# A fused attention and LoRA-MoE layer on eight cores: the last two weight slabs taken tile by tile, and LN1 transposes woven into query units

## The diff under test

The last two slabs of base_W (16 groups) are no longer taken slab after slab: a list gives an order in which slab 7 follows slab 6 tile by tile, at a distance of two to three groups. So that both slabs are in SBUF, the last piece gets a buffer of its own, in the room of the router's weights. Each token tile is finished behind its own last group. `attn_T` and `ln2T` are laid out tile by tile; `ostage` grows from four quarters to sixteen, in the room of `ln2T` tiles that are done with, and `zst` moves out of the ring. In the LN1 stage the transposes of tiles 1 to 3 come ahead of the key/value group of the tile before; the first query unit comes before the fifth tile; the transposes of tiles 4 to 6 and 8 to 11 are put into query units at matmuls 0 and 16, those of tile 7 into a key/value group. Some loads at the start change their order, and the second early output group waits for the last query unit on its own.

```diff
+LAST = [(6, 0), (6, 1), (6, 2), (7, 0), (6, 3), (7, 1), (6, 4), (7, 2), (6, 5), (7, 3), (6, 6), (7, 4), (6, 7), (7, 5), (7, 6), (7, 7)]
+def place(n):
+    if n < 112:
+        return n // 8, n % 8
+    return 8 + LAST[n - 112][0], LAST[n - 112][1]
...
-    attn_T = sb("attn_T", (128, H, TOWN), BF16, RA)
-    ln2T = sb("ln2T", (128, KT, TOWN), BF16, RA)
+    attn_T = sb("attn_T", (128, NT, H, 128), BF16, RA)
+    ln2T = sb("ln2T", (128, NT, KT, 128), BF16, RA)
...
-    ostage = [sb(f"ostage_{i}", (128, 1024), F32, RING + 8192 + 4096 * i) for i in range(4)]
-    zst = [sb(f"zst_{i}", (128, 1024), BF16, RING + 8192 + 16384 + 2048 * i) for i in range(4)]
+    ostage = [sb(f"ostage_{i}", (128, 1024), F32, RA + 4096 * i) for i in range(2 * NT)]
+    zst = [sb(f"zst_{i}", (128, 1024), BF16, M1 + 15072 + 2048 * i) for i in range(4)]
+    piece_x = sb("piece_x", (128, 8, OC), BF16, M1 + 2272)
...
+        def stage(t, k):
+            if k < 2:
+                return ostage[2 * t + k]
+            return ostage[2 * max(t - 1, 0) + k - 2]
...
                 load_x(0)
+                load_x(1)
                 sync.dma_start(out=ck[0][:, :], in_=ck_l[0]).then_inc(s_ck[0], 16)
                 sync.dma_start(out=ck[1][:, :], in_=ck_l[1]).then_inc(s_ck[1], 16)
-                load_x(1)
...
-                    if i == 3:
+                    if i == 4:
                         sync.dma_start(out=cos_s[:, :], in_=cosT[:, :]).then_inc(s_rot, 16)
...
-                        i = (2, 4, 5, 6)[h]
+                        i = 2 + h
                         gpsimd.wait_ge(s_x[i % 3][1], 16 * (i // 3 + 1))
...
-                for g in range(64):
+                for g in range(63):
                     if 36 <= g < 39:
                         gpsimd.wait_ge(s_g, 65 + 2 * (g - 36))
                     load_piece(g)
+                    if g == 48:
+                        gpsimd.wait_ge(s_r, NT)
+                        gpsimd.dma_start(out=piece_x[:, :, :], in_=base_l[7, 3]).then_inc(s_wx, 16)
...
-                gpsimd.wait_ge(s_g, 120)
                 for t in range(NT):
                     gpsimd.wait_ge(s_sp0[t], 16)
...
+                def tile_with_query(i, U):
+                    for k in range(KT):
+                        if k in (0, 16):
+                            transposes(i, k // 8)
+                            transposes(i, k // 8 + 1)
+                        q_matmul(U, k)
+                def tile_with_kv(i):
+                    for k in range(KT):
+                        if k in (0, 16):
+                            transposes(i, k // 8)
+                            transposes(i, k // 8 + 1)
+                        kv_matmul(i - 1, k)
...
-                for i in range(NTX):
-                    transposes(i)
-                    if i >= 4:
-                        for k in range(KT):
-                            q_matmul(i - 4, k)
+                for g in range(4):
+                    transposes(0, g)
+                for i in range(1, 4):
+                    for g in range(4):
+                        transposes(i, g)
+                    kv(i - 1)
+                    if i >= 2:
+                        k_transpose(i - 2)
+                kv(3)
+                k_transpose(2)
+                for k in range(KT):
+                    q_matmul(0, k)
+                for i in range(4, 7):
+                    tile_with_query(i, i - 3)
+                    if i < 6:
+                        kv(i)
+                    k_transpose(i - 1)
+                tile_with_kv(7)
+                kv(7)
+                k_transpose(6)
+                for i in range(8, NTX):
+                    tile_with_query(i, i - 4)
                     kv(i)
-                    if i >= 1:
-                        k_transpose(i - 1)
+                    k_transpose(i - 1)
...
+                            if early % 30 == 0:
+                                tensor.wait_ge(s_qr, 63 + early // 30)
                             if early == 0:
-                                tensor.wait_ge(s_qr, 64)
...
-                for t in range(NT):
-                    p = t & 1
-                    evict(120 + t)
+                def finish(t):
...
-                        if t >= 1:
-                            scalar.wait_ge(s_os[k], 16 * t)
-                        scalar.activation(out=ostage[k][:, :], in_=proj[:, t, 1024 * k:1024 * k + 1024], func=AF.Identity, scale=rs[p][:, :], bias=cfin[p][:, :]).then_inc(s_fo, 1)
+                        if k >= 2 and t < 2:
+                            scalar.wait_ge(s_os[0][k - 2 if t == 0 else k], 16)
+                        elif k >= 2:
+                            scalar.wait_ge(s_os[t - 1][k - 2], 16)
+                        scalar.activation(out=stage(t, k)[:, :], in_=proj[:, t, 1024 * k:1024 * k + 1024], func=AF.Identity, scale=rs[p][:, :], bias=cfin[p][:, :]).then_inc(s_fo, 1)
+                for n in range(112, 128):
+                    s, t = place(n)
+                    evict(n)
+                    if s == 15:
+                        finish(t)
```

More of the change, by code:

```diff
@@ L212, in build_program @@
         s_zl = [sem(f"s_zl{i}") for i in range(4)]
-        s_os = [sem(f"s_os{i}") for i in range(4)]
+        s_os = [[sem(f"s_os{t}_{k}") for k in range(4)] for t in range(NT)]
+        s_wx = sem("s_wx")
         def ln1T_tile(k0, k1, i):
@@ L247, in _ @@
                     sync.wait_ge(s_bl, 8 * (h + 1))
-                    sync.dma_start_transpose(out=attn_T[:, h, :].rearrange("p (b r) -> p b r", b=NT), in_=bl[h & 1][:, :, :].rearrange("p b d -> p (b d)")).then_inc(s_at[h & 1], 16)
+                    sync.dma_start_transpose(out=attn_T[:, :, h, :], in_=bl[h & 1][:, :, :].rearrange("p b d -> p (b d)")).then_inc(s_at[h & 1], 16)
                 def load_xb(t, hf):
@@ L271, in _ @@
                         sync.wait_ge(s_add, 4 * t + k + 1)
-                        sync.dma_start(out=out_hbm[t * 128:(t + 1) * 128, 1024 * k:1024 * k + 1024], in_=ostage[k][:, :]).then_inc(s_os[k], 16)
-                for k in range(4):
-                    sync.wait_ge(s_os[k], 16 * NT)
+                        sync.dma_start(out=out_hbm[t * 128:(t + 1) * 128, 1024 * k:1024 * k + 1024], in_=stage(t, k)[:, :]).then_inc(s_os[t][k], 16)
+                for t in range(NT):
+                    for k in range(4):
+                        sync.wait_ge(s_os[t][k], 16)
             @block.gpsimd
@@ L335, in _, with transposes @@
             def _(tensor):
[L336 to L344, removed]
+                def transposes(i, g):
+                    G = 4 * i + g
+                    tensor.wait_ge(s_app, 2 * i + g // 2 + 1)
+                    if G >= 2:
+                        tensor.wait_ge(s_tpe, G - 1)
+                    for k in range(8):
+                        mm = tensor.transpose(psT[G & 1][:, k * 128:(k + 1) * 128], xt[:, (8 * g + k) * 128:(8 * g + k + 1) * 128], identB[:, :])
+                    mm.then_inc(s_tp, 1)
                 def q_matmul(U, k):
@@ L354, in q_matmul, with kv_matmul @@
                         mm.then_inc(s_q, 1)
+                def kv_matmul(i, k):
+                    if k == 0:
+                        tensor.wait_ge(s_tpe, 4 * i + 4)
+                        if i >= 2:
+                            tensor.wait_ge(s_vev, i - 1)
+                    if i == 0 and k % 8 == 0:
+                        tensor.wait_ge(s_wkv[k // 8], 16)
+                    mm = tensor.matmul(ps[2 + (i & 1)][:, 0:256], ln1T_tile(k, k + 1, i)[:, 0, :], wkv[:, k, :], start=(k == 0), stop=(k == KT - 1))
+                    if k == KT - 1:
+                        mm.then_inc(s_kv, 1)
                 def kv(i):
-                    tensor.wait_ge(s_tpe, 4 * i + 4)
-                    if i >= 2:
-                        tensor.wait_ge(s_vev, i - 1)
                     for k in range(KT):
[L361 to L364, removed]
+                        kv_matmul(i, k)
+                def tile_with_query(i, U):
[10 more added lines that the diff above has]
+                        kv_matmul(i - 1, k)
                 def k_transpose(i):
@@ L403, in group_matmul @@
                 def group_matmul(n, k):
-                    s, t = n // 8, n % 8
+                    s, t = place(n)
                     g = 4 * s + k // 8
+                    weights = piece_x if g == 63 else piece[g % 7]
                     if t == 0 and k % 8 == 0:
-                        tensor.wait_ge(s_w[g % 7], slot_uses(g))
+                        if g == 63:
+                            tensor.wait_ge(s_wx, 16)
+                        else:
+                            tensor.wait_ge(s_w[g % 7], slot_uses(g))
                     if k == 0 and n >= 4:
@@ L410, in group_matmul @@
                     src = attn_T if n < 64 else ln2T
-                    mm = tensor.matmul(GB[n % 4][:, :], src[:, k, t * 128:(t + 1) * 128], piece[g % 7][:, k % 8, :], start=(k == 0), stop=(n < 64 and k == KT - 1))
```

(30 more changed lines are left out.)

## The program it belongs to

```python
# x: (2, 4096, 4096) float32
x = x + _layernorm(_L0_attn_ref(_layernorm(x), Wq, Wk, Wv, Wo))
x = x + _layernorm(_L0_ffn_ref(_layernorm(x), base_W, router_W, lora_A, lora_B))

# attention: 32 query heads of 128, one key and one value head, rope on Q and K,
# windows of 512 that step by 256, sigmoid scores normed by their sum,
# neighbouring windows blended by a linear ramp; then out @ Wo.T
# ffn: base = x @ base_W.T; softmax router over 8 experts, top 2;
#      mid = x @ lora_A[e] (rank 16) * weight; base + 2 * mid @ lora_B
```

## The kernel as it stood

| what | before |
|---|---|
| time, median of 3 runs | 1760.99 us (1758.07 to 1761.1) |
| the profiled execution's own time | 1757.67 us |
| span of its slowest core (core 3) | 1756.1 us |
| spans of all cores | 1740.8 to 1756.1 us |
| TensorE matmul busy | 1634.1 us (93%) |
| VectorE busy | 695.6 us (40%) |
| ScalarE busy | 638.6 us (36%) |
| query matmuls (L352) | 504.6 us, 2048 of 380 ns |
| base_W matmuls (L411, from ln2T) | 454.4 us, 2048 of 379 ns |
| chain that ended last | TensorE 81%, DMA 12%, ScalarE 3% |

### Profiler output for the unedited kernel

The page is one execution under the profiler, slowest core; times in us unless marked ns, Lnnn a source line. Parts: engine busy times, 40 slices in busy tenths (PEclk is TensorE's granted clock), DMA queues, the critical chain, the costliest instruction groups (busy, mean ns, idle before and its releaser), DMA issues.

```text
span 1756.1 us, 28089 instructions; the slowest of 8 cores (1740.8 to 1756.1 us)
## 1 busy us (share of the span) xinstructions
PE 1634.1 (93%) x9824; PEld 868.9 (49%) x9824; DVE 695.6 (40%) x1960; ACT 638.6 (36%) x1063; POOL 79.9 (5%) x155
## 2 busy tenths in 40 slices
PE   2799999999999999999999999998999999999990
PEld 1555565666666566544444444444654444444440
DVE  3465467666677666730010001037721000000244
ACT  3766455555555555520000000039510000000244
POOL 0000000000000000000000000000000000000011
PEclk9899999999999999999999999998999999999995
DMA  9975376666654433465435542587543553255299
GB/s 250 260 226 110 57 103 100 92 98 99 85 91 72 76 65 63 71 103 83 77 58 96 96 66 52 99 174 224 134 70 57 99 99 56 50 93 99 62 266 271
DMA packets 67688, 193.28 MB, mean 110 GB/s; under 512 B 38240, under 2 KB 40800, under 8 KB 51808
## 3 DMA queue, kind: packets, MB, share of 16 engines
q0 software_dynamic: 18784, 121.74, 41.5%
q1 hardware_dynamic: 47328, 68.44, 14.0%
q10 hardware_dynamic: 1440, 1.31, 0.3%
HBM read 271.26 MB, written 33.55 MB: 174 GB/s over the span
## 4 chain that ended last, share of the span: by engine, by line
PE 81%; DMA 12%; ACT 3%; issue 2%; DVE 1%; ACTq 0%; POOL 0%; DVEq 0%; SPq 0%; POOLq 0%
PE ps_all L411 40%; PE ps_all L352 25%; PE ps_all L399 5%; PE ps_all L383 5%; DMA piece<-wo_l 4%; DMA out<-ostage 3%; PE ps_all L363 3%; DMA wkv<-wkv_l 2%; DMA piece<-base_l 1%; ACT ostage L912 1%; PE ps_all L490 1%; PE ps_all L473 1%; DMA xb<-xb_scratch 1%; ACT ln1T L755 1%; PE ps_all L421 1%
## 5 line engine op out<-in xcount | busy, mean ns | idle before, releaser
L352 PE MATMUL ps_all<-ln1T,wq 128*128 128x512 bf16 x2048 | 504.6, 380 | 0.0
L411 PE MATMUL ps_all<-piece,attn_T 128*128 128x512 bf16 x2048 | 449.9, 381 | 9.1 <-DVE rt L566 4.3
L411 PE MATMUL ps_all<-piece,ln2T 128*128 128x512 bf16 x2048 | 454.4, 379 | 0.6 <-DMA piece<-base_l 0.5
L613 DVE BATCH_NORM_STATS2 bnp<-proj 128x6 f32<-128x512 bf16 x128 | 87.8, 692 | 669.7 <-ACT proj L796 669.7
L768 ACT ACTIVATE sig<-ps_all,kb 128x512 bf16<-128x512 f32 x384 | 263.1, 687 | 243.8 <-PE ps_all L383 242.8
L411 PEld LDWEIGHTS ps_all<-piece,attn_T 128*128 128x128 bf16 x2048 | 200.3, 98 | 252.2 <-issue 17.9
L796 ACT ACTIVATE proj<-ps_all 128x512 bf16<-128x512 f32 x128 | 75.9, 596 | 680.0 <-PE ps_all L411 352.1
L411 PEld LDWEIGHTS ps_all<-piece,ln2T 128*128 128x128 bf16 x2048 | 199.2, 98 | 240.0 <-issue 3.3
L352 PEld LDWEIGHTS ps_all<-ln1T,wq 128*128 128x128 bf16 x2048 | 200.2, 98 | 162.6 <-issue 1.1
L383 PE MATMUL ps_all<-qT,krT 128*128 128x256 bf16 x768 | 144.7, 273 | 2.0 <-ACT sig L768 2.0
L399 PEld LDWEIGHTS ps_all<-v_sb,sig 128*128 128x128 bf16 x1536 | 100.3, 98 | 31.2 <-issue 2.2
(11 more groups left out here) (86 smaller groups left out, 788.3 us busy)
## 6 DMA issues: line engine op xcount, KB each, us to landing
wq<-wq_l POOLq DMA_DIRECT2D x32, 1024.0 KB, 10.5
piece<-wo_l POOLq DMA_DIRECT2D x32, 1024.0 KB, 15.5
piece<-base_l POOLq DMA_DIRECT2D x32, 1024.0 KB, 15.2
xst<-x_ext SPq DMA_DIRECT2D x24, 1024.0 KB, 16.0
out<-ostage SPq DMA_DIRECT2D x32, 512.0 KB, 7.9
xb_scratch<-x_ext POOLq DMA_DIRECT2D x8, 1024.0 KB, 18.3
xb<-xb_scratch SPq DMA_DIRECT2D x16, 512.0 KB, 7.1
z_scratch<-proj SPq DMA_DIRECT2D x16, 512.0 KB, 7.7
```

What stands on the lines that cost most here:

```text
L352: mm = tensor.matmul(ps[6 + (U & 1)][:, :], wq[h & 3][:, k, :], ln1T[:, k, 512 * half:512 * half + 512], start=(k == 0), stop=(k == KT - 1))
L411: mm = tensor.matmul(GB[n % 4][:, :], src[:, k, t * 128:(t + 1) * 128], piece[g % 7][:, k % 8, :], start=(k == 0), stop=(n < 64 and k == K ...
L613: vector.bn_stats(bnp[:, t, s, :], proj[:, t, s * OC:(s + 1) * OC]).then_inc(s_st, 1)
```

## Forecast, written ahead of the run

The prediction put the time where the change acts in TensorE's waits for x and LN1 at the start and in output DMA after the matmuls: 1761 - 11 - 25 = 1725 us, range 1712 to 1742.

## Measured

Change in run time: -2.2%.

The changed kernel took 1721.37 us (median of 4 runs) against 1759.92 us; the ratio of the runs is 0.9777, with a 95% interval of 0.9758 to 0.9796. The profiled execution took 1722.71 us, its slowest core (core 4) a span of 1721.0 us, and the cores lie between 1709.7 and 1721.0 us.

A forecast was written before the change was run, and what follows sets the result against it.

The forecast's parts named there:

- the end: After the last matmuls, where output leaves over DMA: the end lies near 1730 instead of 1756 us, a gain of 25 us.
- the start: LN1 stage, where TensorE waits for tiles of x and their LN1: earlier transposes and weaving gain 11 us in all.
- only the last three tiles are open when the matmuls are nearly done, the end lies 21 us behind them, 25 us saved: Output tail: tiles complete every 14.2 us against 12.6 us of DMA, leaving about 8.4 MB or 33 us open at 1695.
- The first query unit starts at about 66 instead of 78 us: LN1 stage: second tile's work falls into ScalarE's 14.03 us wait, and the first query unit no longer waits for the fifth tile.
- the later tiles follow ScalarE at about 10 us each: LN1 stage, tiles after the second: they come at ScalarE's pace, about 10 us each, up to the first query unit.
- Weaving takes 0.6 to 1 us off a tile: Query units at the start: transposes woven in take away ScalarE's evictions between them, 0.6 to 1 us of 13.74 a tile.
- The step that was to make it slower: Finishing tiles on ScalarE: waits for stores stop evictions and TensorE, 6 us per tile, start gains nothing: 1765 us; slower 0.04.

## Looking back

### Why the prediction was right

Forecast were 1725 us, 1712 to 1742; measured were 1721.4. The sum was near, but its parts were not all right: the end was, the start was put 4 us too large, and a gain of 5.5 us in the attention stage was missing. The last two nearly cancel, and that is luck. The parts were told apart by runs of the changed kernel without the transposition of the attention output, each with one thing altered; with nothing else altered it took 1720.42 us, which is the time that they stand against.

**The main cause: with the last two slabs taken tile by tile, output leaves under matmuls, and 22 of the 35 us by which the cores' mean span became shorter come from that.** Before, no token tile was complete until the last slab, and the DMA moved 8 GB/s from 1620 to 1650 us; then 25 MB had to go, and it took 45.6 us beyond the last matmul (mean of the cores). After, 222 GB/s flow in the same stretch, and 23.5 us are left. The first store is issued 78.8 us before the last matmul instead of 43.2 (means of the cores). With only the order of these sixteen groups put back, and the sixteen staging buffers and the earlier reload kept, the kernel took 1746.41 us against 1720.42, and 48.0 us stood behind the last matmul again. With only the staging put back to four buffers and the order kept, it took 1721.36 us, with 23.5 us behind the last matmul. So the order does it, and the staging is worth about 1 us.

**The step "only the last three tiles are open when the matmuls are nearly done, the end lies 21 us behind them, 25 us saved"** held. The forecast looked 14 us before the last matmul; there, at 1684 us on core 4, the stores of five tiles had been issued and those of three not. On the slowest core the time behind the last matmul went from 47.6 to 22.5 us, 25.1 us; as the mean of the cores from 45.6 to 23.5. The forecast came from two rows, matmuls per group (7.1 us) and DMA rate (250 GB/s): 12.6 us of DMA for a tile against 14.2 us of matmuls. The forecast took what is left for a matter of DMA rate alone; the chain shows the reloads of the residual for the last two tiles, 10.41 and 7.27 us for 256 KB each, each started when one of the four reload buffers came free. The Trainium skill, "Perfetto Trace Analysis", Optimization Strategy, says that where the most-contended engine changes over time, interleaving those regimes can help; this trace agrees, with 8 GB/s under matmuls before and 222 after.

**The step "the start gains 11 us" was mis-sized: it measured 6.9 us.** With the start alone put back, attention began at 185.0 us instead of 178.1 (the time, on another chip, was 1727.95 us). Inside that step two terms were wrong in opposite directions:

- "The first query unit starts at about 66 instead of 78 us": it starts at 75.8. The second tile's transposes did fall into the wait for wkv, as forecast. What failed is "the later tiles follow ScalarE at about 10 us each". ScalarE takes its steps in the kernel's order, and ahead of the third tile's LN1 stood the eviction of the first tile's v, which needs the first key/value group and with it the same wkv load: a wait of 9.59 us, and 5.26 us ahead of the fourth tile. With these evictions moved behind the next tile's LN1, the last key/value group ahead of the first query unit began at 64.0 instead of 72.0 us (means of the cores). At the first of these two places x would have held ScalarE nearly as long (7.42 us in that run, for the third tile's statistics), so about 2 us were to be had there, and the rest at the second. The first query unit itself came only 2.3 us sooner in that run, since the edit made TensorE wait 4.7 to 6.9 us for an eviction of k; so it is not shown what the better order alone would give at the end.
- "Weaving takes 0.6 to 1 us off a tile": it takes 1.44 (13.74 to 12.30 us between key/value groups), since ScalarE's evictions left the chain there. The eighth tile, without a query unit to hide in, gives part of it back, as forecast: from there to the ninth tile's transposes TensorE had 13 us for about 9.5 us of work. In all, first query unit to attention went from 106.8 to 102.5 us.

**What the prediction had left out: one wait, worth 5 us.** The change also lets the first early output group start when the last query unit but one has had its rope, and the diff shows it in one line. Before, TensorE stood 4.27 us there, with nothing else to issue in order, and 6.0 us passed between the last query matmul and the first output matmul; after, 1.7. With that wait alone put back the time was 1726.82 us against 1720.42, and the attention stage took 584.8 us instead of 579.6. The row was on the page of the profile before, as 9.1 us of idle time ahead of the output matmuls with 4.3 us of it put down to that rope; the forecast gave the new wait no term.

**The step that was to make it slower** (finishing a tile holds up evictions, and these TensorE) did not come true: Wo and base_W stages changed by 0.4 us and less, even with four staging buffers. Between the completions of the first six tiles lie 14.2 us each (7.1 us for the last two), and a 512 KB store landed in 7.5 us at the median.

### What to carry to other kernels

When a result needs the last of several weight slabs, take the last two slabs together, tile by tile: here it cost one more buffer of 1 MB for weights, and turned half of a tail of DMA into DMA under matmuls. More staging buffers alone only moved the wait from the stores to the reloads. Look for it in the bandwidth by slice: in this kernel a stretch of nearly idle DMA (8 GB/s) just ahead of a tail that was full of it was the sign. Before sizing a reordering at the start of a kernel, list what the kernel has put on each engine ahead of the step that is to come sooner, and when the bytes for it arrive; and in a diff, price every wait that changes against the idle time that its line shows on the page.

### What the runs showed of the hardware

In each pair of cores (0 and 1, 2 and 3, 4 and 5, 6 and 7), in every run with a profile, one core took longer from the attention's end to the last Wo matmul than the other. In the kernel after these were 449.4 and 454.1, 450.0 and 455.4, 455.9 and 449.7, 449.5 and 454.8 us; which core of the pair it was changed from run to run. The DMA moved 99 GB/s on core 4 over 760 to 1200 us. The Trainium skill, "HBM Reference", Specifications (TRN2), says that two cores share an HBM domain, which would fit a pair that contends for weights; no run here shows that this is the cause. This difference sets which core of a pair is the slower one, so single cores of two kernels should not be compared stage by stage without it.

With plain order and sixteen staging buffers the DMA moved 284 to 327 GB/s behind the matmuls, and 250 to 307 in the kernel before with its four buffers, yet the tail was no shorter (48.0 and 45.6 us). The first store was issued 43.1 and 43.2 us before the last matmul in these two, and 78.8 us before it in the kernel after, with 23.5 us of tail (means of the cores): the start of the output tells them apart, not the rate.
